# A decoder layer: VectorE's order of work in the attention, the squared norm, and the exit codes of the path

## The edit

In the attention, VectorE takes the reduction of the squares (`sum_sq`) ahead of the sums with the attention; the statistics of tile b are taken right behind the sum of tile b + 1; four values are moved out, and the other four alternate with the first four normalisations. The squared norm of a normalised row was the product of -0.5 with the squares that ScalarE made from PSUM; now GpSimd makes variance times the reciprocal deviation squared, ScalarE scales the identity by it (one 128 x 128 tile a sequence), and one product with -0.5 * 256 replaces two. In the path stage the pass `exits` on VectorE is gone: TensorE adds code * STEP and the steps in PSUM by two bf16 products, and the scan `spread` reads them there; the order of the passes in a pair of rows is changed.

```diff
@@ -450,6 +452,10 @@
                         pool.tensor_tensor(heads(c2), heads(c2), per_head(rec_e), ALU.mult).then_inc(prob_done, 1)
                     if k is not None:
                         inverse_deviation(pool, k, moments_b, eps_b, rstd_b)
+                        pool.wait_ge(rstd_b, k + 1)
+                        pool.tensor_tensor(spread_y, moments[:, :, 1], rstd[:, :], ALU.mult).then_inc(spread_y_done, 1)
+                        pool.wait_ge(spread_y_done, k + 1)
+                        pool.tensor_tensor(square_y, spread_y, rstd[:, :], ALU.mult).then_inc(square_y_done, 1)
                     if f is not None:
                         pool.wait_ge(prob_done, f + 1)
                         pool.wait_ge(logp_done, f + 1)
...
@@ -499,10 +505,8 @@
                         for c in range(KC):
                             pe.matmul(bank(1, b)[:, 0:P], ctx_t[:, b, c, :], xn_t[:, b, c, :],
                                       start=(c == 0), stop=False)
-                        for c in range(KC):
-                            ins = pe.matmul(bank(1, b)[:, 0:P], neg_half[:, :], e_buf[:, b, c, :],
-                                            start=False, stop=(c == KC - 1))
-                        ins.then_inc(dist_psum, 1)
+                        pe.matmul(bank(1, b)[:, 0:P], neg_half_d[:, :], e_buf[:, b, 0, :],
+                                  start=False, stop=True).then_inc(dist_psum, 1)
 
                 def kept_queries(b):
 
@@ -642,11 +646,13 @@
                         for b in range(G):
                             act.activation(ctx_row[:, b, :], ctx_row[:, b, :], ACT.Square,
                                            accum_out=ctx_norm[:, b:b + 1]).then_inc(norm_ready, 1)
+                        act.wait_ge(square_y_done, k + 1)
+                        for b in range(G):
+                            act.activation(e_buf[:, b, 0, :], ident[:, :], ACT.Copy, scale=square_y[:, b:b + 1])
                         for b in range(G):
                             act.wait_ge(ynt_psum, k * G + (b + 1))
-                            act.activation(xn_t[:, b, :, :].rearrange("p c n -> p (c n)"), bank(1, b), ACT.Copy)
-                            act.activation(e_buf[:, b, :, :].rearrange("p c n -> p (c n)"), bank(1, b),
-                                           ACT.Square).then_inc(ynt_ready, 1)
+                            act.activation(xn_t[:, b, :, :].rearrange("p c n -> p (c n)"), bank(1, b), ACT.Copy)\
+                               .then_inc(ynt_ready, 1)
                     if f is not None:
                         act.wait_ge(l2_in_done, f + 1)
                         act.activation(l2, mean_sq, ACT.Sqrt).then_inc(l2_done, 1)
@@ -782,22 +788,34 @@
                         dve.tensor_reduce(head_grid(sum_e), heads(c2), AX.X, ALU.add).then_inc(sum_e_done, 1)
                         dve.wait_ge(sum_e_done, f + 1)
                         dve.reciprocal(rec_e, sum_e).then_inc(rec_e_done, 1)
+                        dve.wait_ge(squared, f + 1)
+                        dve.tensor_reduce(head_grid(sum_sq), heads(c1), AX.X, ALU.add).then_inc(sum_sq_done, 1)
                     if k is not None:
                         dve.wait_ge(x_res_ready, k + 1)
-                        for b in range(G):
+                        def add_attention(b):
+
                             dve.wait_ge(attn_psum, k * G + (b + 1))
                             dve.tensor_tensor(x_res[:, b, :], x_res[:, b, :], bank(1, b), ALU.add)\
                                .then_inc(x1_ready, 1)
-                        moments_of(dve, k, lambda b: x_res[:, b, :], stats_b, moments_b,
-                                   before_tile=lambda b: dve.wait_ge(x1_ready, k * G + (b + 1)))
-                    if f is not None:
-                        evacuate(dve, f, v_buf, b_qv_sb[:, D:2 * D], v_psum, v_ready, range(G))
-                    if k is not None:
-                        normalise(dve, k, lambda b: x_res[:, b, :], lambda b: yn[:, b, :], rstd_b, yn_ready)
-                    if f is not None:
-                        dve.wait_ge(squared, f + 1)
-                        dve.tensor_reduce(head_grid(sum_sq), heads(c1), AX.X, ALU.add).then_inc(sum_sq_done, 1)
-
+
+                        def next_attention(b):
+
+                            if b + 1 < G:
+                                add_attention(b + 1)
+                            dve.wait_ge(x1_ready, k * G + (b + 1))
+                        add_attention(0)
+                        moments_of(dve, k, lambda b: x_res[:, b, :], stats_b, moments_b, before_tile=next_attention)
+                    if f is not None:
+                        evacuate(dve, f, v_buf, b_qv_sb[:, D:2 * D], v_psum, v_ready, range(BANKS))
+                    if k is not None:
+                        dve.wait_ge(rstd_b, k + 1)
+                    for b in range(G):
+                        if k is not None:
+                            dve.tensor_scalar(yn[:, b, :], x_res[:, b, :], moments[:, b, 0:1], rstd[:, b:b + 1],
+                                              ALU.subtract, ALU.mult).then_inc(yn_ready, 1)
+                        if f is not None and b < G - BANKS:
+                            evacuate(dve, f, v_buf, b_qv_sb[:, D:2 * D], v_psum, v_ready, [BANKS + b])
+                    if f is not None:
                         dve.wait_ge(mean_q_done, f + 1)
                         dve.scalar_tensor_tensor(mean_sq, mean_q, float(DK), mean_q, ALU.mult, ALU.mult)\
                            .then_inc(score_step, 1)
@@ -843,7 +861,8 @@
         cost = carve(HALF + 1, P + 1)
         upper = carve(HALF, P)
         code = carve(2, 2 * P, dt=BF16)
-        steps_2j = carve(P)
+        steps_2j = carve(2, P, dt=BF16)
+        step_ident = carve(P, dt=BF16)
         steps_256 = carve(2 * P)
         fold = carve(HALF)
         twice = carve(2 * HALF, rows=HALF)
@@ -866,7 +885,7 @@
         cost_loaded = [sem(f"cost_loaded{c}") for c in range(CHUNKS)]
         fold_made = sem("fold_made")
         upper_done, row_done = sem("upper_done"), sem("row_done")
-        stop_done, up_done, code_done, scan_done = sem("stop_done"), sem("up_done"), sem("code_done"), sem("scan_done")
+        stop_done, up_done, code_psum, scan_done = sem("stop_done"), sem("up_done"), sem("code_psum"), sem("scan_done")
         far_psum, middle_step = sem("far_psum"), sem("middle_step")
         ends_psum, ends_in = sem("ends_psum"), sem("ends_in")
         followed, passed_done = sem("followed"), sem("passed_done")
@@ -898,13 +917,26 @@
                 pool.memset(cost[:, 0, 1:P + 1], BIG).then_inc(edge_made, 1)
                 pool.memset(cost[:, 1:HALF + 1, 0], BIG).then_inc(edge_made, 1)
                 pool.memset(cost[:, 0, 0:1], 0.0).then_inc(edge_made, 1)
-                pool.tensor_scalar(steps_2j, iota_2j[:, :], STEP, None, ALU.mult).then_inc(edge_made, 1)
+                pool.memset(steps_2j[:, :, :], 0.0).then_inc(edge_made, 1)
+                pool.wait_ge(edge_made, 4)
+                pool.tensor_scalar(steps_2j[0:1, :, :], iota_2j[0:1, :].unsqueeze(1).to_broadcast([1, 2, P]), STEP, None,
+                                   ALU.mult).then_inc(edge_made, 1)
+                pool.tensor_scalar(step_ident, ident[:, :], STEP, None, ALU.mult).then_inc(edge_made, 1)
                 pool.tensor_scalar(steps_256, iota_256[:, :], STEP, None, ALU.mult).then_inc(edge_made, 1)
                 pool.memset(codes[:, 0:1], 0.0).then_inc(edge_made, 1)
                 pool.memset(passed, 0.0).then_inc(edge_made, 1)
 
             @block.tensor
             def _(pe):
+                pe.wait_ge(edge_made, 9)
+                for m in range(PAIRS):
+                    exits = ps[4 + m % 2][:, 0:2 * P]
+                    pe.wait_ge(up_done, m + 1)
+                    if m > 1:
+                        pe.wait_ge(scan_done, m - 1)
+                    pe.matmul(exits, step_ident, code[:, m % 2, :], start=True, stop=False)
+                    pe.matmul(exits, ones_bf[:, :], steps_2j.rearrange("p i j -> p (i j)"), start=False, stop=True)\
+                      .then_inc(code_psum, 1)
                 pe.wait_ge(row_done, HALF)
                 pe.matmul(ps[0][0:HALF, 0:P], ident[:, HALF:P], cost[:, HALF, P:0:-1],
                           start=True, stop=True).then_inc(far_psum, 1)
@@ -920,7 +952,7 @@
                 dve.tensor_tensor(fold, ident[:, 0:HALF], ident[:, HALF:P], ALU.add).then_inc(fold_made, 1)
                 dve.tensor_copy(twice.rearrange("p (h s) -> p h s", h=2),
                                 ident[0:HALF, 0:HALF].unsqueeze(1).to_broadcast([HALF, 2, HALF])).then_inc(fold_made, 1)
-                dve.wait_ge(edge_made, 7)
+                dve.wait_ge(edge_made, 9)
 
                 def above(i):
 
@@ -950,41 +982,32 @@
                 def ups(m):
 
                     if m > 1:
-                        dve.wait_ge(scan_done, m - 1)
+                        dve.wait_ge(code_psum, m - 1)
```

(28 more changed lines are left out.)

## The program it belongs to

```python
x = x + attention(layernorm(x))                  # 16 heads, the 3 to 10 best queries of each
D = sqrt(max(aa + bb - 2 * a @ b.T, 0))          # a = ctx, b = layernorm(x), 128 x 128 a sequence
R = dtw_cost(D)                                  # R[i,j] = D[i,j] + min(up, left, diagonal)
i_idx, j_idx, valid = backtrack(R)
x = x + zeros.at[j_idx].add(ctx[i_idx] * valid)
x = x + experts(layernorm(x))                    # 8 experts, 2 for each row
```

## The kernel as it stood

| | before |
|---|---|
| time, median of 3 runs | 1670.76 us (1670.68 to 1673.7) |
| the profiled execution, its time and its span | 1673.24 us, 1671.4 us |
| TensorE busy, share of the span | 1183.0 us, 71% |
| VectorE busy | 1241.0 us, 74% |
| ScalarE busy | 689.7 us, 41% |
| GpSimd busy | 635.5 us, 38% |
| one attention turn (first sum at 305.46 us, of the next turn at 372.42) | 66.96 us |
| path stage, first `above` to the last copy of its codes | 606.51 to 731.0 us |
| granted TensorE clock, mean | 0.851 |

### Its profile

The page is one execution under the profiler, slowest core; times in us unless marked ns, Lnnn a source line. Parts: engine busy times, 40 slices in busy tenths (PEclk is TensorE's granted clock), DMA queues, the critical chain, the costliest instruction groups (busy, mean ns, idle before and its releaser), DMA issues. The chain is left out here.

```text
span 1671.4 us, 26229 instructions
## 1 busy us (share of the span) xinstructions
PE 1183.0 (71%) x6392; PEld 933.7 (56%) x6393; DVE 1241.0 (74%) x3225; ACT 689.7 (41%) x1768; POOL 635.5 (38%) x578
## 2 busy tenths in 40 slices
PE   5589898898998710025664399999999999999000
PEld 4578787787787610024554166667666676666000
DVE  4788878888877549976785377778777787776486
ACT  2266555664665410014443044444444444444132
POOL 4252341531523100003777333333433334334596
PEclk9799999999999765556665699999999999999555
DMA  2304034042141226526763312111121111210595
GB/s 86 101 1 139 30 108 138 0 138 86 52 138 58 82 72 244 173 96 236 253 230 115 99 50 65 52 62 60 60 66 53 61 60 58 66 49 34 206 350 204
DMA packets 130368, 176.78 MB, mean 106 GB/s; under 512 B 11660, under 2 KB 109712, under 8 KB 128016
## 3 DMA queue, kind: packets, MB, share of 16 engines
q1 hardware_dynamic: 117648, 142.53, 26.7%
q0 software_dynamic: 12672, 33.71, 5.4%
HBM read 114.05 MB, written 63.19 MB: 106 GB/s over the span
## 5 line engine op out<-in xcount | busy, mean ns | idle before, releaser
L1550 PE MATMUL bank<-arena 128*128 x1088 | 241.1, 380 | 0.5 <-ACT arena L1578 0.5
L1531 PE MATMUL bank<-arena 128*128 x544 | 240.2, 594 | 0.1
L1550 PEld LDWEIGHTS bank<-arena 128*128 128x128 f32 x1088 | 204.6, 191 | 27.2 <-issue 0.7
L1486 POOL DMA_INDIRECT pair_out_scratch<-arena x136 | 138.0, 1015 | 198.5 <-ACT arena L1585 164.7
L1622 DVE TENSOR_TENSOR arena<-bank,arena 128x512 f32<-128x512 f32 x136 | 94.0, 691 | 142.8 <-PE bank L1531 142.8
L1531 PEld LDWEIGHTS bank<-arena 128*128 128x128 f32 x544 | 103.6, 191 | 116.8 <-issue 115.1
L1184 POOL DMA_INDIRECT slots_scratch<-arena x128 | 123.8, 967 | 78.8 <-issue 72.5
L1572 ACT ACTIVATE arena<-bank 128x256 f32<-128x256 f32 x136 | 45.3, 384 | 244.1 <-PE bank L1521 244.1
L1595 ACT ACTIVATE arena<-arena 128x512 f32<-128x512 f32 x136 | 85.7, 630 | 103.2 <-DVE arena L1643 100.0
L491 PE MATMUL bank<-arena 128*128 128x256 f32 x512 | 118.1, 387 | 9.9 <-DVE arena L390 9.9
L491 PEld LDWEIGHTS bank<-arena 128*128 128x128 f32 x512 | 98.1, 194 | 26.0 <-issue 12.9
(11 more groups left out here) (258 smaller groups left out, 2791.0 us busy)
## 6 DMA issues: line engine op xcount, KB each, us to landing
arena<-slots_scratch SPq DMA_DIRECT2D x136, 129.0 KB, 2.2
arena<-x_dram SPq DMA_DIRECT2D x34, 512.0 KB, 4.4
arena<-ctx_rows_dram SPq DMA_DIRECT2D x32, 512.0 KB, 6.9
arena<-pair_out_scratch SPq DMA_DIRECT2D x32, 512.0 KB, 7.8
x_scratch<-arena SPq DMA_DIRECT2D x14, 1024.0 KB, 7.1
arena<-x_scratch SPq DMA_DIRECT2D x28, 512.0 KB, 8.0
arena<-ctx_cols_dram SPq DMA_DIRECT2D x16, 512.0 KB, 9.4
arena<-w_dram SPq DMA_DIRECT2D x16, 512.0 KB, 10.5
```

The costliest lines, as they stand in the source:

```text
L1486: pool.indirect_dma_start(out=pair_out[:, :], out_offset=bass.IndirectOffsetOnAxis(ap=dest_now[j][:, u:u + 1], axis=0), in_=y[j][:, u, :], ...
L1531: ins = pe.matmul(ps[u][:, :], xs_t[:, u, c, :], pick(w1_sb, e[u])[:, :, c, :].rearrange("p e n -> p (e n)"), start=(c == 0), stop=(c == K ...
L1550: ins = pe.matmul(ps[4 + u][:, 0:D], h_t[:, u, c, :], pick(w2_sb, e[u])[:, :, c, :].rearrange("p e n -> p (e n)"), start=(c == 0), stop=(c ...
```

## Measured

Run time went down by 1.1%.

The changed kernel took 1653.66 us (median of 4 runs, 1651.72 to 1657.26), against 1672.23 us for the kernel before in the same comparison: a ratio of 0.9889, 95% interval 0.9865 to 0.9913, or 18.6 us less. The forecast was 39 us less, with 1649 us as its upper bound.

The account below looks back on a forecast made before the run. VectorE was taken to set the attention's pace, with gaps waiting for TensorE. Seven full turns at 4.4 us give 31, the last turn 3, the path stage 5: 39 us less, hence 1632; put at 1633 us, range 1622 to 1649.

Parts of the forecast that it names:

- The alternation, limited first by TensorE's 0.88 a tile, then by the 0.56 of a normalisation: End of an attention turn: move-outs alternate with normalisations, at 0.88 then 0.56 us each, until about 321.3 us.
- The reduction first, statistics in the gaps.: Attention turn: the 2.27 us reduction runs while TensorE fills four banks, statistics fill gaps between sums; aggregation ends at 313.4 us.
- The score's wait for TensorE's distances takes some back.: Attention turn: this wait and semaphore latencies reduce the gain from 4.9 to 4.4 us a turn.
- The squared norm.: Last attention turn: eight shorter distance products, less ScalarE's scaled identities, count within its gain of about 3 us.
- The path stage, where VectorE loses a pass a pair of rows: Path stage: 0.2 us net for each of 31 pairs, 6 us, taken as 5 because TensorE's products barely hide.
- The other side: TensorE at half its clock through the attention, near 1685 us.: Attention: tiles at about 1.3 us instead of 0.88 add some 7 us a turn; chance of slower 0.03.

## Afterwards

### Why the prediction was wrong

**The main cause.** The change gave 18.6 us instead of 39 because VectorE now reaches its normalisations just as GpSimd starts a product of 4.51 us over 128x2048 elements (log-probability times probability), and one normalisation is held until that product is over: 4.31 us instead of 0.41, in each of the seven full turns. TensorE idles meanwhile and makes the next distances partly at 1.2 GHz. With the product cut to 8 elements the changed kernel took 1622.07 us instead of 1653.66, and the kernel before 1653.97 instead of about 1672: with that product out of the way, the change is worth 31.9 us. So the collision accounts for 13 of the 20 us that are missing. Of the other 7, some 4.6 (an estimate) lie in the seventh full turn: there the cut also freed the kernel before of a second collision (a comparison of 80x1024 took 1.21 us instead of 4.43) and of a stretch at 1.2 GHz, while the changed kernel kept both. The rest stays open.

The Trainium skill, page "SBUF — State Buffer", section "Who interferes with whom", says that VectorE and GpSimd share one pair of SBUF ports as an exclusive lock: whoever takes it first holds it for its whole instruction and the other waits. On VectorE a tensor_scalar pass from SBUF to SBUF can need the pair, in its two-port modes, and a pass with two inputs in SBUF contends with a GpSimd pass that reads SBUF. By that rule both kinds of pass can be held and a pass with a PSUM operand goes free, and the traces agree: 4.31 us instead of 0.41 for the normalisation, 4.51 instead of 0.29 for a sum of two 128x128 tiles in SBUF when the product was put behind the normalisations, and the usual 0.42 for a value move-out, which reads PSUM. That the normalisation runs in a two-port mode no run here shows; undisturbed it takes 0.41 us, about as long as the 0.42 of a two-input pass of its size.

**"The alternation, limited first by TensorE's 0.88 a tile, then by the 0.56 of a normalisation".** This was the forecast for the stretch in which value move-outs and normalisations alternate, 6.0 us of a turn, and it is the step that failed. 0.56 was 4.51 us divided by eight. No normalisation takes 0.56 us: eight take 2.68 us when GpSimd is still, and the rest was 1.8 us of standing still behind the product that had been running for 2.4 us. Carried to a schedule in which the normalisations start 0.5 us ahead of the product instead of 2.4 us behind its start, an average says nothing; the block there is nearly the whole product. From the first normalisation to the end of the last the changed kernel took 8.1 us, and 4.8 with the product cut. The term of the sum that was mis-sized was 4.4 us gained a turn; it measured 1.49, and 4.04 with the product cut in both kernels.

**The reduction first, statistics in the gaps.** Right: the waits ahead of the sums fell from 30.2 to 3.9 us, and the statistics were aggregated 8.9 us behind the start of the turn's reciprocal, where 9.2 were forecast (before: 10.9).

**"The score's wait for TensorE's distances takes some back."** Right in kind, but for another reason than queueing: the wait grew by 3 us over seven turns since TensorE came late and at a lower clock out of the time in which it had idled behind the blocked pass, and the wait for ScalarE's root (2.6 us in all) came on top. With the product cut the wait is back at 0.42 us in such a turn, 3.0 us over seven.

**The squared norm.** It was counted only in the last turn, which was forecast to give 3 us and gave 2.1. With the squared norm alone put back a full turn is 0.44 us longer and the kernel's time can't be told apart (1655.42 us).

**The path stage, where VectorE loses a pass a pair of rows.** Right: 5.9 us against 5, 2.43 us a pair against 2.62, and TensorE's two products hid behind the other passes.

**The other side: TensorE at half its clock through the attention, near 1685 us.** The half clock did appear, but in the turn looked at for about 3.4 us behind the block (an estimate from 0.86 over 3.6 us and 0.69 over 3.8 us), and over six turns the mean was 0.94 against 0.97 before, so it took back a little and turned nothing round.

The rest of the kernel took 944.3 us against 942.6; nothing there was changed, and runs of one kernel differ by more than that.

### What to carry to other kernels

When a group of equal instructions has a mean that its own shape does not explain, look at each one alone before using the mean: a pass that is held by another engine shows as a long instruction, not as a wait, so neither the list of waits nor the idle time tells of it. Before VectorE's passes are moved, list what GpSimd runs at the new time; passes that work only in SBUF, of one input with scalars or of two inputs, stood still behind a GpSimd pass, while those that read one operand from PSUM, the statistics and a plain reduction did not. Moving the GpSimd pass only moved the block to the next such pass (1649.41 us); to win the 30 us it must be smaller, elsewhere, or beside passes that read PSUM (of these only the smaller one was run: 1622.07 us).

### What the runs showed of the hardware

- Beside a GpSimd multiplication in SBUF, one normalisation (tensor_scalar, 128x256) took 4.31 to 4.59 us instead of 0.41, and a 128x128 sum of two SBUF tiles 4.51 instead of 0.29. GpSimd's own pass kept its length, 4.50 to 4.53 us, whether it held VectorE up for 1.4 us (first turn of the kernel before) or for 4.2 (the changed kernel with the old squared norm).
- In the seventh full turn of the kernel before, a comparison of 80x1024 with both inputs in SBUF took 4.43 us instead of 1.21 beside a GpSimd addition of 3.81 us.
- In the same turns the sum of a PSUM and an SBUF tile (0.42 us) and the statistics (0.42 us) ran at their usual length beside GpSimd passes of 3.69 and 4.51 us, and so did a reduction of 128x2048 in SBUF (2.23 us, 2.27 elsewhere) beside the one of 3.69.
- TensorE's granted clock went to a mean of 0.69 over 319.3 to 323.1 us, after a stretch of 4.3 us in which it was busy for 2.46; with the product cut it stayed at 1.00 over the same part of the turn.
- A scan of 128x256 that reads one operand from PSUM took 0.69 us, against 0.66 to 0.67 with both in SBUF.
